# Attention loop of a one-core vision-transformer kernel: the value product of an iteration moved into the next iteration's score stage

## The chip, the cores and the metric

The kernel runs on one core of a Trainium2 chip. The metric is the device time of one execution in microseconds (us), lower is better.

## What is computed

The reference is a small vision tower on 32 images of 49 tokens: a patch embedding to 256 channels, one layer of linear attention with decay over 16 heads of 64 channels, and a mixture of 32 experts with two shared ones. The change lies in the attention alone:

```python
xn = _layer_norm(x, ln_gamma, ln_beta)
Q = (xn @ WQ.T + bQ).reshape(batch, seq_len, N_HEADS, D_HEAD)
K = (xn @ WK.T + bK).reshape(batch, seq_len, N_HEADS, D_HEAD)
V = (xn @ WV.T + bV).reshape(batch, seq_len, N_HEADS, D_HEAD)
gate = jax.nn.silu(xn @ Wg.T + bg).reshape(batch, seq_len, N_HEADS, D_HEAD)
alpha = jax.nn.sigmoid(alpha_logit)
def step(h, qkv):
    q, k, v = qkv
    h = alpha[None, :, :, None] * h + k[:, :, :, None] * v[:, :, None, :]
    o = jnp.einsum('bhi,bhij->bhj', q, h)
    return (h, o)
...
o = o * gate
y = o.reshape(batch, seq_len, D_INNER) @ WO.T + bO
```

The kernel does the recurrence as attention without a softmax: keys and queries are scaled with powers of the decay, their products are masked to the causal pairs of one image, and the masked products weight the values.

## The kernel before, in words

All tokens (1568) are held in four blocks of 392, and the 1024 inner channels in eight chunks of 128 (two heads). The attention runs over 32 iterations `it`, one for each chunk and block; a loop of three passes holds eight iterations each (`turn`), and the last eight are written out. Every engine has its own list of instructions in a fixed order, and they meet at semaphores alone. In one iteration:

- TensorE (`turn` under `block.tensor`): `score(it)` multiplies scaled keys and queries, in three widths of result rows: four products of 80 keys (`far(g, 2)`), then eight of 34 and 48 keys (`near(g, 2)`, `far(g, 1)`), then twelve of 32 and 16 keys. Then `project(it + 1)`: keys, queries, values and gates of the next iteration, each six matmuls of 128x392 (three passes of high and low parts over two halves of the 256 channels, lines 424 to 426), into banks 0 to 3. Then `mix_values(it)`: eight products of masked scores with values (line 550), 64 result rows each, into bank 5. Then `turn_values(it + 1)`: four transposes of the next values (line 510) into bank 4. A product of f32 operands in `score` and `mix_values` shows as two records in the trace; each with its weight load.
- VectorE: `mask_scores(it)` (line 919, two instructions), `scale_keys(it + 1)` (line 888, four), `scale_queries(it + 1)` (lines 900 and 909, eight), `gate_heads(it)` (line 928).
- ScalarE: `values(it + 1)`, which copies the projected values out of bank 2 (line 1185), waits for the transposes, and copies them into `v_tok` (line 1188); then `gates(it + 1)` (line 1194), SiLU of bank 3, which also waits for `gate_heads(it)` (`s_og_done`).
- GpSimd splits the next chunk's weights into high and low parts, and SyncE loads them; neither list is touched.

The waits that matter: `score(it)` waits for the keys and queries of `it` scaled (`s_k_scaled`, `s_q_scaled`) and for the mask of `it - 1` (`s_masked`). `project` waits, matrix by matrix, until the last reader of its bank is done: `s_k_scaled`, `s_q_scaled`, `s_v_copied` and, for the gates, `s_gated`. `scale_keys` waits for `s_k_proj`, `scale_queries` for `s_q_proj`, `gate_heads` for `s_pv` of `mix_values` and for `s_gated`.

Of the kernel before, what the change touches and what calls it, by code (L numbers as in the profile page):

```python
# [46 lines left out]
BLOCKS = TOKENS // BT  # L47
# [22 lines left out]
STEPS = 2 * BLOCKS  # L70
PAIRS = (EXPERTS + SHARED) // 2
MATS = 4
# [9 lines left out]
def build(nc, patches, w_tok, w_qkvg, w_o, w_ffn, params, w_route, b_route, ident_d, causal_d,  # L82
          comb_rows, out):
    with ExitStack() as ctx:
# [3 lines left out]
        def sem(name):  # L88
            return ctx.enter_context(nc.semaphore(name))
# [24 lines left out]
        def cut(t, at, n):  # L114
            return t[:, at:at + n], at + n


        at = 0
        q_dec, at = cut(work, at, 2 * GROUPS * QCOLS)
        k_dec, at = cut(work, at, GROUPS * KCOLS)  # L120
        probs, at = cut(work, at, 2 * BT)
        v_ch, at = cut(work, at, BT)
        v_tok, at = cut(work, at, GROUPS * P)
        gate, at = cut(work, at, BT)
# [12 lines left out]
        at = 0  # L137
        y_ch, at = cut(work, at, KD * BT)
        h2_tok, at = cut(work, at, GROUPS * D)
        x3_tok, at = cut(work, at, GROUPS * D)  # L140
        x3_ch, at = cut(work, at, KD * BT)
        comb_sb, at = cut(work, at, BT)
        comb_sb = comb_sb[0:2 * EXPERTS, :]

        at = CH * TOKENS // 2
# [3 lines left out]
        h_ch, at = cut(og, at, KD * BT)  # L149
        z_tok, at = cut(og, at, GROUPS * D)  # L150
        xn_ch, at = cut(og, at, KD * BT)
# [4 lines left out]
        at = 0  # L156
        silu_g, weighted, hidden, comb = [], [], [], []
        for e in range(2):
            t, at = cut(og, at, BT)
            silu_g.append(t)  # L160
            t, at = cut(og, at, BT)
            weighted.append(t)
            t, at = cut(og, at, BT)
            hidden.append(t)
        for k in range(2):
            t, at = cut(og, at, 2 * BT)
# [5 lines left out]
        def xn_at(part, k, b):  # L172
            return xn[part][:, k * TOKENS + b * BT:k * TOKENS + (b + 1) * BT]
# [82 lines left out]
        s_masked = sem("masked")  # L256
# [49 lines left out]
        def weight_parts(w, cols):  # L306

            return w[:, 0:cols], w[:, cols:2 * cols]
# [111 lines left out]
        def _(pe):  # L420
            def three_pass(dst, terms):

                for k, (wh, wl, xh, xl, first, last) in enumerate(terms):
                    pe.matmul(dst, wl, xh, start=first, stop=False)  # L424
                    pe.matmul(dst, wh, xh, start=False, stop=False)  # L425
                    mm = pe.matmul(dst, wh, xl, start=False, stop=last)  # L426
                return mm
# [64 lines left out]
            def project(c, b, it, w, first=False, mats=range(MATS)):  # L492
                pe.wait_ge(s_chunk_split, 2 * (c + 1))
                pe.wait_ge(s_xn_split, b + 1)
                hi, lo = weight_parts(wbuf[w], CHUNK_COLS)
                ready = (s_k_proj, s_q_proj, s_v_proj, s_g_proj)
                for m in mats:
                    if not first:
                        pe.wait_ge((s_k_scaled, s_q_scaled, s_v_copied, s_gated)[m], it)
                    cols = [slice((m * KD + k) * P, (m * KD + k + 1) * P) for k in range(KD)]  # L500
                    three_pass(bank[m][:, 0:BT], [
                        (hi[:, cols[k]], lo[:, cols[k]], xn_at(0, k, b), xn_at(1, k, b), k == 0, k == KD - 1)
                        for k in range(KD)]).then_inc(ready[m], 1)

            def turn_values(it, first=False):
                pe.wait_ge(s_v_copied, it + 1)
                if not first:
                    pe.wait_ge(s_v_ready, it)
                for g in range(GROUPS):
                    mm = pe.transpose(bank[4][0:GT, g * P:(g + 1) * P], v_ch[:, g * GT:(g + 1) * GT], ident[:, :])  # L510
                mm.then_inc(s_v_turned, 1)

            def score(it):
                pe.wait_ge(s_k_scaled, it + 1)
                pe.wait_ge(s_q_scaled, it + 1)
                pe.wait_ge(s_masked, 2 * it + 2)
                dst = [bank[6 + g // 2][:, (g % 2) * 2 * GT:(g % 2 + 1) * 2 * GT].rearrange("p (h t) -> p h t", h=2)
                       for g in range(GROUPS)]

                def far(g, j):  # L520
                    k0 = SPAN_T * j
                    n_far = SPAN_TOKENS[j] if j else SPAN_T // 2
                    return pe.matmul(dst[g][0:FAR_KEYS[j], :, k0:k0 + n_far], k_far[j][:, g, :],  # L523
                                     q_dec[:, :, g * GT + k0:g * GT + k0 + n_far], start=True, stop=True)

                def near(g, j):
                    k0, n = SPAN_T * j, SPAN_TOKENS[j]
                    return pe.matmul(dst[g][k0:k0 + n, :, k0 + SPAN_T // 2:k0 + n], k_near[:, g, k0:k0 + n],  # L528
                                     near_queries(slice(0, P), slice(0, 2), j)[:, :, g, :], start=True, stop=True)

                for g in range(GROUPS):
                    far(g, 2)
                for g in range(GROUPS):
                    near(g, 2)
                    far(g, 1)
                for g in range(GROUPS):
                    near(g, 1)
                    far(g, 0)
                    mm = near(g, 0)
                    if g % 2:  # L540
                        mm.then_inc(s_scores, 1)

            def mix_values(it):
                pe.wait_ge(s_v_ready, it + 1)
                pe.wait_ge(s_og_done, it + 1)
                for g in range(GROUPS):
                    if g % 2 == 0:
                        pe.wait_ge(s_masked, 2 * it + g // 2 + 3)
                    for h in range(2):
                        mm = pe.matmul(bank[5][h * D_HEAD:(h + 1) * D_HEAD, g * GT:(g + 1) * GT],  # L550
                                       v_tok[0:GT, g, h * D_HEAD:(h + 1) * D_HEAD],
                                       probs[0:GT, (2 * g + h) * GT:(2 * g + h + 1) * GT], start=True, stop=True)
                mm.then_inc(s_pv, 1)

            def turn(q, last=False):
                for u in range(STEPS):
                    it = STEPS * q + u
                    score(it)
                    end = last and u == STEPS - 1
                    n = u + 1  # L560
                    if not end:
                        project(2 * q + n // BLOCKS, n % BLOCKS, it + 1, (n // BLOCKS) % 2)
                    mix_values(it)
                    if not end:
                        turn_values(it + 1)


            project(0, 0, 0, 0, first=True, mats=(0,))
# [8 lines left out]
            turn_z(BLOCKS - 1)  # L577
            pe.wait_ge(s_xn_read, 2 * BLOCKS)
            pe.wait_ge(s_zeroed, 1)
            with pe.Fori(0, CH // 2 - 1) as q:  # L580
                turn(q)
            turn(CH // 2 - 1, last=True)


# [167 lines left out]
        def _(dve):  # L752
# [16 lines left out]
            n = [0]  # L769
# [145 lines left out]
            def mask_scores(it):  # L915

                for k in range(2):
                    dve.wait_ge(s_scores, 2 * it + k + 1)
                    dve.tensor_tensor(  # L919
                        probs[0:GT, k * BT:(k + 1) * BT].bitcast(I32).rearrange("p (n t) -> p n t", n=4),  # L920
                        bank[6 + k][0:GT, 0:BT].bitcast(I32).rearrange("p (n t) -> p n t", n=4),
                        causal[0:GT, :].rearrange("p (o t) -> p o t", o=1).broadcast_to([GT, 4, GT]),
                        ALU.bitwise_and).then_inc(s_masked, 1)

            def gate_heads(c, b, it):
                dve.wait_ge(s_pv, it + 1)
                dve.wait_ge(s_gated, it + 1)
                dve.tensor_tensor(og_at(c, b), bank[5][:, 0:BT], gate, ALU.mult).then_inc(s_og_done, 1)

            def turn(q, last=False):  # L930
                for u in range(STEPS):
                    it = STEPS * q + u
                    mask_scores(it)
                    if not (last and u == STEPS - 1):
                        c = 2 * q + (u + 1) // BLOCKS
                        scale_keys(c, it + 1)
                        scale_queries(c, it + 1)
                    gate_heads(2 * q + u // BLOCKS, u % BLOCKS, it)
                    w = u // BLOCKS
                    if u % BLOCKS == 0 and not (last and w == 1):  # L940
                        fetch_biases(2 * q + w + 1, 1 - w)
# [7 lines left out]
            dve.wait_ge(s_res_done, BLOCKS)  # L949
            dve.memset(bank[6][:, 0:BT], 0.0).then_inc(s_masked, 1)  # L950
            dve.memset(bank[7][:, 0:BT], 0.0).then_inc(s_masked, 1)  # L951
            with dve.Fori(0, CH // 2 - 1) as q:
                turn(q)
            turn(CH // 2 - 1, last=True)
# [604 lines left out]
```

## Time and profile before

| | |
|---|---|
| median of 3 runs | 802.78 us (801.5 to 805.2) |
| profiled execution: own time | 801.63 us |
| profiled execution: span in the trace | 799.9 us |
| TensorE busy | 773.0 us, 97% of the span |
| VectorE busy | 508.1 us, 64% |
| ScalarE busy | 290.3 us, 36% |
| GpSimd busy | 255.7 us, 32% |
| mean granted TensorE clock | 0.994 |

The span is that of the program's instructions in the trace; the execution's own time is 1.7 us longer. The attention loop reaches from the first score product at 59.86 us to the start of the output projection at 301.51 us; the experts take the rest. Busy time of TensorE is modelled from the starts of its pipelined matmuls, so one with 100% may still be slower than need be; its speed is read from the distance of starts.

### The profile page before, as it was taken

What the parts mean: (1) busy time and instruction counts of PE and PEld (TensorE: products, weight loads), DVE (VectorE), ACT (ScalarE), POOL (GpSimd) and SP (SyncE); (2) the same over time, 40 slices, a digit from 0 to 9 for tenths busy, and PEclk for the clock granted to TensorE, in tenths of its full rate; (3) what the DMA queues carried; (4) which work ended last, traced back from release to release, by engine and by line L of the source; (5) the groups of instructions that cost most, each with busy time, mean ns of one, the idle gap of its engine ahead of it and who ended that gap; (6) DMA issues with size and microseconds to landing.
All of it is one profiled execution on the core that took longest, in us unless ns stands there. A gap on an engine that the chain in (4) does not pass through costs nothing.

```text
span 799.9 us, 16812 instructions
## 1 busy us (share of the span) xinstructions
PE 773.0 (97%) x5960; PEld 748.6 (94%) x5960; DVE 508.1 (64%) x1279; ACT 290.3 (36%) x567; POOL 255.7 (32%) x228
## 2 busy tenths in 40 slices
PE   6869999999999999998999999999999999999998
PEld 6759999999999999988999999999999999999997
DVE  5886767767777673489655555555555555555554
ACT  6562122122121225864333333333333333334332
POOL 5650220220214027715333333333333333333332
PEclk9999999999999999999999999999999999999999
DMA  7300000000003001001222232322322133322122
GB/s 264 131 27 2 27 18 11 26 4 23 0 0 106 2 2 40 1 2 46 86 100 101 64 106 107 103 64 96 100 100 100 64 106 105 104 70 90 61 61 100
DMA packets 25908, 52.37 MB, mean 65 GB/s; under 512 B 3344, under 2 KB 20624, under 8 KB 25872
## 3 DMA queue, kind: packets, MB, share of 16 engines
q1 hardware_dynamic: 25872, 51.90, 20.3%
q8 instruction: 22, 0.36, 0.2%
q14 instruction: 14, 0.11, 0.0%
HBM read 50.08 MB, written 1.81 MB: 65 GB/s over the span
## 4 chain that ended last, share of the span: by engine, by line
PE 86%; DVE 9%; ACT 1%; issue 1%; POOL 1%; DMA 1%; SPq 0%; DVEq 0%; ACTq 0%
PE bank L424 25%; PE bank L425 24%; PE bank L426 24%; PE bank L523 4%; PE bank L550 3%; PE bank L528 3%; PE bank L510 2%; DVE moving_parts L757 1%; DMA gated_heads<-in_w_tok 1%; DVE gated_heads L867 1%; DVE router L972 1%; POOL xn_lo L1392 1%; DVE small L844 0%; DVE router L984 0%; PE bank L457 0%
## 5 line engine op out<-in xcount | busy, mean ns | idle before, releaser
L1483 POOL TENSOR_TENSOR gated_heads<-gated_heads 128x392 f32<-128x392 f32 x128 | 132.0, 1032 | 274.5 <-ACT gated_heads L1304 274.3
L1069 DVE TENSOR_TENSOR gated_heads<-bank,gated_heads 128x392 f32<-128x392 f32 x136 | 76.7, 566 | 165.1 <-POOL gated_heads L1483 144.5
L424 PE MATMUL bank<-xn_hi,weights_even 128*128 128x392 f32 x416 | 144.4, 347 | 3.9 <-DVE gated_heads L1069 2.6
L425 PE MATMUL bank<-xn_hi,weights_even 128*128 128x392 f32 x416 | 141.8, 341 | 0.0
L426 PE MATMUL bank<-xn_lo,weights_even 128*128 128x392 f32 x416 | 141.0, 339 | 0.0
L424 PE MATMUL bank<-xn_hi,weights_odd 128*128 128x392 f32 x384 | 132.8, 346 | 0.6 <-DVE gated_heads L1069 0.6
L425 PE MATMUL bank<-xn_hi,weights_odd 128*128 128x392 f32 x384 | 130.8, 341 | 0.0
L426 PE MATMUL bank<-xn_lo,weights_odd 128*128 128x392 f32 x384 | 130.1, 339 | 0.0
L1304 ACT ACTIVATE gated_heads<-bank 128x392 f32<-128x392 f32 x136 | 67.4, 499 | 165.9 <-PE bank L426 165.8
L1309 ACT ACTIVATE moving_parts<-gated_heads 128x392 fp32r<-128x392 f32 x136 | 71.6, 529 | 98.8 <-DVE gated_heads L1069 98.8
L424 PEld LDWEIGHTS bank<-xn_hi,weights_even 128*128 128x128 f32 x416 | 78.1, 188 | 5.4 <-DVE gated_heads L1069 2.9
L426 PEld LDWEIGHTS bank<-xn_lo,weights_even 128*128 128x128 f32 x416 | 78.2, 188 | 0.0
L425 PEld LDWEIGHTS bank<-xn_hi,weights_even 128*128 128x128 f32 x416 | 78.2, 188 | 0.0
L1073 DVE TENSOR_TENSOR moving_parts<-gated_heads,moving_parts 128x392 fp32r<-128x392 f32 x128 | 72.0, 562 | 8.0
L424 PEld LDWEIGHTS bank<-xn_hi,weights_odd 128*128 128x128 f32 x384 | 72.0, 188 | 1.6 <-DVE gated_heads L1069 1.0
L426 PEld LDWEIGHTS bank<-xn_lo,weights_odd 128*128 128x128 f32 x384 | 72.1, 188 | 0.0
L425 PEld LDWEIGHTS bank<-xn_hi,weights_odd 128*128 128x128 f32 x384 | 72.0, 188 | 0.0
L1089 DVE TENSOR_TENSOR token_store<-bank,token_store 128x392 f32<-128x392 f32 x136 | 70.1, 557 | 1.0 <-PE bank L426 1.0
L1185 ACT ACTIVATE work<-bank,small 128x392 f32<-128x392 f32 x32 | 18.8, 588 | 129.1 <-PE bank L426 129.1
L523 PE MATMUL bank<-work 128*80 128x68 f32 (+2 forms) x768 | 60.6, 220 | 4.0 <-DVE bank L951 4.0
L919 DVE TENSOR_TENSOR work<-bank,causal 98x392 int32<-98x392 int32 x64 | 33.2, 561 | 46.3 <-PE bank L528 46.3
L888 DVE SCALAR_TENSOR_TENSOR work<-bank,channel_params,powers_k 128x64 f32<-128x64 f32 (+3 forms) x128 | 51.2, 463 | 16.6 <-PE bank L426 16.6
(147 smaller groups left out, 1379.9 us busy)
## 6 DMA issues: line engine op xcount, KB each, us to landing
gated_heads<-comb_dram SPq DMA_DIRECT2D x128, 196.0 KB, 3.3
weights_raw<-in_w_ffn SPq DMA_DIRECT2D x17, 768.0 KB, 5.7
weights_raw<-in_w_qkvg SPq DMA_DIRECT2D x8, 512.0 KB, 4.0
gated_heads<-in_patches SPq DMA_DIRECT2D x4, 588.0 KB, 6.3
gated_heads<-in_patches SPq DMA_DIRECT2D x4, 392.0 KB, 4.6
out_ch<-token_store SPq DMA_DIRECT2D x4, 392.0 KB, 2.3
weights_raw<-in_w_o SPq DMA_DIRECT2D x2, 512.0 KB, 5.8
gated_heads<-in_patches SPq DMA_DIRECT2D x4, 196.0 KB, 3.4
```

The costliest lines, as they stand in the source:

```text
L424: pe.matmul(dst, wl, xh, start=first, stop=False)
L425: pe.matmul(dst, wh, xh, start=False, stop=False)
L426: mm = pe.matmul(dst, wh, xl, start=False, stop=last)
L523: return pe.matmul(dst[g][0:FAR_KEYS[j], :, k0:k0 + n_far], k_far[j][:, g, :], q_dec[:, :, g * GT + k0:g * GT + k0 + n_far], start=True, s ...
L888: ins = dve.scalar_tensor_tensor(out=dst, in0=src[:, :, 0:n], scalar=par[:, bass.ds(PB + c, 1)], in1=table.rearrange("p (o t) -> p o t", o ...
L919: dve.tensor_tensor(probs[0:GT, k * BT:(k + 1) * BT].bitcast(I32).rearrange("p (n t) -> p n t", n=4), bank[6 + k][0:GT, 0:BT].bitcast(I32) ...
L1069: dve.tensor_tensor(hidden[e], bank[2 * e + 1][:, 0:BT], silu_g[e] if shared else weighted[e], ALU.mult).then_inc(s_hidden_done, 1)
L1073: dve.tensor_tensor(mov_at(b % 2, 2 * e + 1), hidden[e], mov_at(b % 2, 2 * e).bitcast(F32), ALU.subtract).then_inc(s_hid_lo, 1)
L1089: ins = dve.tensor_tensor(acc(b, m), bank[4 + 2 * (b % 2) + m][:, 0:BT], acc(b, m), ALU.add)
L1304: act.activation(silu_g[e], bank[2 * e][:, 0:BT], ACT.Silu).then_inc(s_silu_done, 1)
L1309: act.activation(mov_at(b % 2, 2 * e), hidden[e], ACT.Copy).then_inc(s_hid_hi, 1)
L1483: pool.tensor_tensor(weighted[e], silu_g[e], comb[b % 2][:, e * BT:(e + 1) * BT], ALU.mult).then_inc(s_weighted_done, 1)
```

## The change

`mix_values(it)` leaves its place behind the projections and is called inside `score(it + 1)`, between the products of 34 and 48 keys and those of 32 and 16. It now waits once for the whole mask of `it`, and no longer for each half. `turn_values(it + 1)` stands between the first two projections (keys, queries) and the last two (values, gates) of `it + 2`. For this, `score(0)` and the projection of iteration 1 are taken out in front of the loop, and a step of the loop is: `score(it + 1)` with `mix_values(it)` in it, keys and queries of `it + 2`, transposes of `it + 1`, values and gates of `it + 2`. On VectorE the mask of `it + 1` comes behind `gate_heads(it)`, and the mask of 0 in front of the loop. ScalarE's list is the same.

```diff
@@ TensorE
-            def score(it):
+            def score(it, mixed=True):
...
                 for g in range(GROUPS):
                     near(g, 2)
                     far(g, 1)
+                if mixed:
+                    mix_values(it - 1)
                 for g in range(GROUPS):
                     near(g, 1)
                     far(g, 0)
...
             def mix_values(it):
                 pe.wait_ge(s_v_ready, it + 1)
                 pe.wait_ge(s_og_done, it + 1)
+                pe.wait_ge(s_masked, 2 * it + 4)
                 for g in range(GROUPS):
-                    if g % 2 == 0:
-                        pe.wait_ge(s_masked, 2 * it + g // 2 + 3)
...
             def turn(q, last=False):
-                for u in range(STEPS):
+                for u in range(STEPS - 1 if last else STEPS):
                     it = STEPS * q + u
-                    score(it)
-                    end = last and u == STEPS - 1
-                    n = u + 1
-                    if not end:
-                        project(2 * q + n // BLOCKS, n % BLOCKS, it + 1, (n // BLOCKS) % 2)
-                    mix_values(it)
-                    if not end:
-                        turn_values(it + 1)
+                    score(it + 1)
+                    n = u + 2
+                    at = (2 * q + n // BLOCKS, n % BLOCKS, it + 2, (n // BLOCKS) % 2)
+                    ahead = not (last and u == STEPS - 2)
+                    if ahead:
+                        project(*at, mats=range(2))
+                    turn_values(it + 1)
+                    if ahead:
+                        project(*at, mats=range(2, MATS))
+                if last:
+                    mix_values(STEPS * q + STEPS - 1)
...
             pe.wait_ge(s_zeroed, 1)
+            score(0, mixed=False)
+            project(0, 1, 1, 0)
@@ VectorE
             def turn(q, last=False):
                 for u in range(STEPS):
                     it = STEPS * q + u
-                    mask_scores(it)
                     if not (last and u == STEPS - 1):
                         c = 2 * q + (u + 1) // BLOCKS
                         scale_keys(c, it + 1)
                         scale_queries(c, it + 1)
                     gate_heads(2 * q + u // BLOCKS, u % BLOCKS, it)
+                    if not (last and u == STEPS - 1):
+                        mask_scores(it + 1)
...
             dve.memset(bank[7][:, 0:BT], 0.0).then_inc(s_masked, 1)
+            mask_scores(0)
```

On TensorE, behind the projection of an iteration, the program before has these instructions (names as in the code; `work` holds keys, queries, masked scores and values; the brackets name the semaphores):

```order
L424 MATMUL bank<-xn_hi,weights_even 128x392 [waits gated]
...
L548 REGISTER_ALU [waits og_done,v_ready]
L550 MATMUL bank<-work 64x98 [waits masked]
L550 MATMUL bank<-work 64x98 x3
L548 REGISTER_ALU
...
L510 MATMUL bank<-identity,work 98x128 [waits v_ready,v_copied]
L510 MATMUL bank<-identity,work 98x128 x3
L516 ISA [waits q_scaled,k_scaled]
L523 MATMUL bank<-work 80x2x34 [waits masked]
```

In the changed program the same stretch, from the queries' projection to the next score products, reads:

```order
L424 MATMUL bank<-xn_hi,weights_even 128x392 [waits q_scaled]
...
L510 MATMUL bank<-identity,work 98x128 [waits v_ready,v_copied]
L510 MATMUL bank<-identity,work 98x128 x3
L424 MATMUL bank<-xn_hi,weights_even 128x392 [waits v_copied,xn_split,chunk_split]
...
L424 MATMUL bank<-xn_hi,weights_even 128x392 [waits gated]
...
L516 ISA [waits q_scaled,k_scaled]
L523 MATMUL bank<-work 80x2x34 [waits masked]
...
L523 MATMUL bank<-work 48x2x32
L548 REGISTER_ALU [waits og_done,v_ready]
L551 MATMUL bank<-work 64x98 [waits masked]
```

The value product no longer stands between the query projection and the next score, the transposes now stand one projection (values) ahead of the one that waits for `gated`, and the value product has moved behind the wait for `q_scaled`.

On VectorE, between the last query scaling of one iteration and the first key scaling of the next, the program before has:

```order
L909 SCALAR_TENSOR_TENSOR work<-bank,channel_params,powers_q 64x72
L928 ISA [waits gated,pv]
L928 TENSOR_TENSOR gated_heads<-bank,work 128x392
L918 ISA
L919 TENSOR_TENSOR work<-bank,causal 98x392 [waits scores]
```

and the changed program has:

```order
L915 SCALAR_TENSOR_TENSOR work<-bank,channel_params,powers_q 64x72
L934 ISA [waits gated,pv]
L934 TENSOR_TENSOR gated_heads<-bank,work 128x392
L924 ISA
L925 TENSOR_TENSOR work<-bank,causal 98x392 [waits scores]
```

The order of kinds in the steady loop is the same; what differs is that `pv` now comes from inside the score stage whose `scores` the mask behind it waits for.

## Rows read from the trace of the kernel before

**Rows 1.** The page, 40 equal slices: TensorE busy, granted TensorE clock, both in tenths
```profile
PE   6869999999999999998999999999999999999998
...
PEclk9999999999999999999999999999999999999999
```

**Rows 2.** Windows, iterations 1 to 30: us, busy time (count) PE PEld DVE ACT POOL, PEclk
```profile
69.20:298.22 229.02, 229.02 (x2762) 211.67 (x2761) 167.76 (x458) 49.90 (x90) 40.29 (x33) 1.00 0.06 19
```

**Rows 3.** Timeline of one iteration, TensorE (start us, length us, engine, line)
```profile
223.81 0.45 PE L424 MATMUL bank<-xn_hi,weights_odd 128*128 128x392 f32 x1
...
228.02 0.34 PE L426 MATMUL bank<-xn_lo,weights_odd 128*128 128x392 f32 x1
228.29 0.89 PE L550 MATMUL bank<-work 98*64 98x98 f32 x16
229.12 0.64 PE L510 MATMUL bank<-identity,work 128*98 128x128 f32 x4
229.59 0.72 PE L523 MATMUL bank<-work 128*80 128x68 f32 x8
...
230.83 0.22 PE L528 MATMUL bank<-work 128*32 128x32 f32 x1
...
231.43 0.45 PE L424 MATMUL bank<-xn_hi,weights_odd 128*128 128x392 f32 x1
```

**Rows 4.** Timeline of the last records of the value product; its durations
```profile
228.68 0.51 PE L550 MATMUL bank<-work 98*64 98x98 f32 x8
...
L550 PE MATMUL bank<-work x512: 247/248/299, 67.9 to 301.3; 98*64 98x98 f32 x171
```

**Rows 5.** Timeline of the same iteration, VectorE
```profile
225.19 1.60 DVE L888 SCALAR_TENSOR_TENSOR work<-bank,channel_params,powers_k 128x64 f32<-128x64 f32 x4 [0.48 <-PE bank L426]
...
228.46 0.70 DVE L909 SCALAR_TENSOR_TENSOR work<-bank,channel_params,powers_q 64x64 f32<-64x64 f32 x3
...
229.34 0.57 DVE L928 TENSOR_TENSOR gated_heads<-bank,work 128x392 f32 x1 [0.18 <-PE bank L550]
...
231.29 1.04 DVE L919 TENSOR_TENSOR work<-bank,causal 98x392 int32<-98x392 int32 x2 [1.39 <-PE bank L528]
```

**Rows 6.** Timeline of the same iteration, ScalarE
```profile
229.79 0.60 ACT L1188 ACTIVATE work<-bank 98x512 f32<-98x512 f32 x1 [1.88 <-PE bank L510]
...
230.29 0.58 ACT L1194 ACTIVATE work<-bank,small 128x392 f32<-128x392 f32 x1
```

**Rows 7.** Timeline of iteration 4: last query scaling, first score product, next projection
```profile
91.17 0.70 DVE L909 SCALAR_TENSOR_TENSOR work<-bank,channel_params,powers_q 64x64 f32<-64x64 f32 x3
...
92.15 0.32 PE L523 MATMUL bank<-work 128*80 128x68 f32 x2
...
94.01 0.44 PE L424 MATMUL bank<-xn_hi,weights_odd 128*128 128x392 f32 x1
```

**Rows 8.** Iteration 3: projection start and key scaling; register operations of the key scaling
```profile
86.38 0.45 PE L424 MATMUL bank<-xn_hi,weights_odd 128*128 128x392 f32 x1
...
87.90 0.28 DVE L888 SCALAR_TENSOR_TENSOR work<-bank,channel_params,powers_k 128x64 f32<-128x64 f32 x1 [0.62 <-PE bank L426]
...
L888 DVEq FUSED_REGOPS  x36: 57/57/110, 64.8 to 240.9; - x36
```

**Rows 9.** Timeline: score(1) starts; then from score(31) to the output projection
```profile
69.20 0.78 PE L523 MATMUL bank<-work 128*80 128x68 f32 x8
...
298.22 0.72 PE L523 MATMUL bank<-work 128*80 128x68 f32 x8
...
299.92 1.04 DVE L919 TENSOR_TENSOR work<-bank,causal 98x392 int32<-98x392 int32 x2 [1.50 <-PE bank L528]
300.64 0.94 PE L550 MATMUL bank<-work 98*64 98x98 f32 x16 [0.51 <-DVE work L919]
301.51 0.45 PE L424 MATMUL bank<-moving_parts,weights_tok_out 128*128 128x392 f32 x1
```

**Rows 10.** Waits, 60 to 303 us: engine, line, what for, us in total, times, longest
```profile
PEld bank L550 <- issue: 8.5, 32, 0.6
```

## The prediction, made before the changed kernel was run

> **What bounds the kernel now.** I read the page first, then the windows, then the timeline of single iterations. In the loop TensorE never rests: over the thirty iterations from score(1) to score(31) it is busy 229.02 of 229.02 us at a granted clock of 1.00 [rows 2], so one iteration takes 229.02/30 = 7.634 us, and VectorE has only 167.76/30 = 5.59 us of work in each. That invites the reading "TensorE bound, so shorten TensorE". The timeline says how close the other loop is. One iteration on TensorE [rows 3]: the projection starts at 223.81 and its 24 matmuls follow each other every 0.18 us; the value product starts at 228.29, the transposes at 229.12, the next score at 229.59, the next projection at 231.43. VectorE beside it [rows 5]: it starts to scale keys at 225.19, 1.38 after the projection started, works without a pause to the last query scaling, which ends at 228.46 + 0.70 = 229.16 (3.97 us), and the score that needs these queries starts at 229.59, only 0.43 later. In iteration 4 the queries end at 91.17 + 0.70 = 91.87 and the score starts at 92.15, 0.28 later [rows 7]. So there are two loops of nearly equal length: TensorE's own list, and TensorE projection, VectorE scaling, TensorE score. The value product and the transposes fill exactly the time in which TensorE would otherwise wait for VectorE.
>
> **What the change takes off TensorE.** The value product writes 64 rows, the projections and transposes before and behind it 128 and 98. Its two edges cost time. The last projection matmul starts at 228.02 and the next could follow 0.18 later, at 228.20; the value product starts at 228.29: 0.09 lost [rows 3]. Its last eight records start from 228.68, last 0.51 in all and 0.247 each, so their last start is 228.94: four pairs with three steps in 0.26, 0.085 a pair [rows 4]. Its first four pairs take 0.39 for 4 x 0.085 = 0.34: 0.05 lost. The transposes come 0.18 behind its last pair instead of 0.085: 0.09 lost. Of the transposes' 0.47 us I take 0.44 as their own. In sum 0.26 us per iteration. Inside the score, next to products of 34 and 48 rows, the value product should cost 8 x 0.085 = 0.68 and no edge of its own, because the change of width from that part to the products of 32 and 16 is there already. The Trainium skill, page "TensorEngine Tiling (Array Packing)", section Key Properties, has the rule behind this: changing the tiling mode drains TensorE. Row and rule agree on the direction, and by the rule alone two drains fewer make the kernel faster; that is the second rival below.
>
> **What it does to the other loop.** The value product leaves the stretch between query projection and next score. TensorE's stretch from projection start to next score was 229.59 - 223.81 = 5.78; without the value product and its edges (0.09 + 0.83) it is 4.86. VectorE's is not shorter: 1.38 + 3.97 = 5.35 after the projection started, plus the handoff. So TensorE will stand at `s_q_scaled`, and the value product is queued behind that very wait. The period is now set by the chain
>
> - queries scaled to first score matmul: 0.28 [rows 7]. It is the nearest row, since TensorE arrives there just about when the wait ends; the wait is followed by a register operation and the mask's wait. The lower bound is 0.16: at 300.64 the value product starts that long behind the end of the first mask, 299.92 + 0.56 (half of 1.04 and the overlap) [rows 9].
> - score: 94.01 - 92.15 = 1.86 in that same iteration [rows 7]; lower bound 231.43 - 229.59 = 1.84 [rows 3].
> - value product inside it: 0.68 [rows 4]. Its three waits are long fulfilled, but the sequencer has to pass them, and it is no longer far ahead after the stop. Nothing in the trace shows this alone; the nearest is the issue idle before the value product, 8.5/32 = 0.27 [rows 10], which also holds the edge. I take 0, since the four 80-row pairs and the eight behind them give the sequencer over a microsecond to get ahead, and keep 0.27 as the upper bound.
> - projection start to key scaling: 1.38 [rows 3, 5]. In iteration 3 it is 87.90 - 86.38 = 1.52 [rows 8]: register operations for a new chunk or a new pass stand behind the wait. They are there in 36/4 = 9 iterations, the first of them before score(1), so 8 x 0.14 / 30 = 0.04 on average. They cost nothing before, since TensorE was the bound.
> - key and query scaling: 3.97 [rows 5].
>
> In sum 0.28 + 1.86 + 0.68 + 1.38 + 0.04 + 3.97 = 8.21 us, 0.58 more than 7.634. Over thirty iterations: +17.3 us. Score(1) itself does not move: at 69.20 nothing ahead of it has changed but the place of the loop's start.
>
> **What stays hidden.** `gate_heads` starts 0.40 behind the last value record (228.94 to 229.34) and takes 0.57 [rows 4, 5]. In the new place the last value record lies 0.18 + 0.60 (230.83 to 231.43) = 0.78 ahead of the projection [rows 3], so the gate runs from -0.38 to +0.19 and the mask, 1.04 long, to about +1.23; the key scaling can start at +1.38. The cover is 0.15 us thin: if it goes, every 0.1 costs 3 us. The bias fetch of every fourth iteration fits about. The transposes bring a new wait: ScalarE copies the values 0.30 behind the last transpose (229.12 + 3 x 0.11 = 229.45 to about 229.79) and starts the SiLU 0.50 later, which takes 0.58 [rows 6], and only then may the gates' projection start. With transposes at +2.25 and the values' projection at +2.69, last transpose at +2.58, the SiLU ends at about +4.00 and the gates start at +4.16 instead of +3.76: TensorE stops for 0.4 us, all behind it is the gates' projection, and TensorE is through at +5.2. Queries are ready at +5.35 and the score starts at +5.63 to +5.67, so this stall is covered by the other; 0.4 us less on VectorE and it would be the bound.
>
> **The end.** Before, score(31) starts at 298.22 and the output projection at 301.51: 3.29 us, in which the value product starts after half the mask [rows 9]. Now score(31) holds the value product of 30 (its last pair at +1.81), the gate runs from +2.21 to +2.78, the mask of 31 to +3.78, the whole of it is waited for, then 0.16 + 0.68 + 0.18: the output projection at +4.8. That is +1.5 us. The stages behind are the same and move by the sum.
>
> **Sum.** 17.3 + 1.5 = 18.8 us. The profiled execution took 801.63 us, so 820.4. The median of the runs is 1.15 us higher; with it the sum is 821.6. The clock should stay: at the start TensorE is busy only 6 or 8 tenths of a slice and the granted clock is at 9 all the same [rows 1].
>
> **Rivals.**
>
> 1. *The sequencer's waits are not hidden*, or the thin cover on VectorE breaks: 0.1 to 0.27 us more per iteration, 823.5 to 828.5. For it: the wait stop ahead of them. Against it: in iteration 4 a score that starts off the wait costs just 0.02 more than another.
> 2. *TensorE stays the bound* (other side: faster). Two edges fewer, 0.26 x 30 = 7.8 us, less the 1.5 at the end: 795.3. It decides if the scaling is done 4.86 - 0.28 = 4.6 us after the projection start rather than 5.35, that is with 0.75 us less on VectorE. Nothing on its list gets shorter, so what speaks for it is only VectorE's idle share; the tiling rule above points here.
> 3. *The new gate wait binds alone*: TensorE from projection start to score 4.86 + 0.4 = 5.26, plus 1.84 + 0.68, is 7.78, +0.15 x 30 + 1.5 = 6.0 us: 807.6, or with a stall of 0.3 as short as 804.6. It needs the scaling faster by 0.35 us, or most of the handoff to vanish.
>
> **Numbers.** A measurement of this kernel tells about 0.5% from no change, 4 us. Forecast 0.83; rival 1 0.08; rival 2 0.04; rival 3 0.05, of which 0.03 falls within 4 us and 0.02 above. So faster 0.04, same 0.03, slower 0.93. The range starts at the lower bounds of the terms, 0.16 + 1.84 + 0.68 + 1.38 + 3.97 = 8.03, +11.9 us and no loss at the end: 813.5; it ends near rival 1's 828.5. I give 813 to 828.
>
> **What would show it.** In the changed trace: TensorE idle ahead of the 80-row score products, released by the last query scaling, in thirty iterations; about 8.2 us from score to score; no idle time on VectorE but some 0.15 us ahead of the key scaling and short waits ahead of gate and mask; a wait of TensorE for the SiLU ahead of the gates' projection, 0.3 to 0.4 us; value records 0.085 apart. Wrong would be: a period under 7.7, or a key scaling that starts later than 1.38 after the projection (cover gone), or a score longer than 2.6 us (waits not hidden).

## The result and the profile after

The changed kernel takes 820.99 us (median of 4 runs, 819.21 to 821.16) against 802.28 us; the ratio is 1.0221, with a 95% interval of 1.0192 to 1.0251. It is slower by 18.7 us on the medians. The profiled execution took 819.21 us, 17.6 more than that of the kernel before.

The page of the changed kernel: TensorE is busy 95% instead of 97%, the clock is granted as before but for one slice [rows 1], and the chain that ended last has twice the share of VectorE, with lines that the kernel before does not have there: key scaling (L894) and query scaling (L906, L915).

```profile
span 817.4 us, 16815 instructions
PE 779.4 (95%) x5960; PEld 745.1 (91%) x5960; DVE 504.8 (62%) x1279; ACT 290.1 (35%) x567; POOL 255.4 (31%) x228
...
PE   6869999999999999999899999999999999999998
...
PEclk9989999999999999999999999999999999999999
...
PE 74%; DVE 18%; issue 3%; ACT 2%; POOL 1%; DMA 1%; DVEq 1%; SPq 0%; ACTq 0%
PE bank L424 21%; PE bank L425 20%; PE bank L426 20%; PE bank L523 5%; DVE work L894 4%; DVE work L915 3%; DVE work L906 3%; PE bank L551 3%; PE bank L528 3%; DVE moving_parts L763 1%; DMA gated_heads<-in_w_tok 1%; DVE gated_heads L873 1%; POOL xn_lo L1400 1%; ACT work L1202 1%; DVE small L850 0%
```

The same chain in the kernel before, by engine:

```profile
PE 86%; DVE 9%; ACT 1%; issue 1%; POOL 1%; DMA 1%; SPq 0%; DVEq 0%; ACTq 0%
```

The stretch that answers to [rows 2], from score(1) to score(31), by windows (us, busy time and count of PE, PEld, DVE, ACT, POOL, then PEclk, DMA share, GB/s):

```profile
68.37:313.78 245.41, 234.65 (x2760) 206.97 (x2761) 165.35 (x457) 49.84 (x90) 39.23 (x32) 1.00 0.06 18
```

The thirty iterations take 245.41 us, 8.180 us each instead of 7.634, and TensorE, which had no idle time, now has 10.76 us of it at a clock of 1.00.

One iteration on TensorE, in the order of [rows 3]; the first row's bracket says how long it was idle and for whom it waited. L551 is the value product, L510 the transposes:

```profile
232.72 0.79 PE L523 MATMUL bank<-work 128*80 128x68 f32 x8 [0.26 <-DVE work L915]
...
233.83 0.30 PE L551 MATMUL bank<-work 98*64 98x98 f32 x1
...
233.93 0.84 PE L551 MATMUL bank<-work 98*64 98x98 f32 x15
...
235.30 0.44 PE L424 MATMUL bank<-xn_hi,weights_odd 128*128 128x392 f32 x1
...
237.55 0.60 PE L510 MATMUL bank<-identity,work 128*98 128x128 f32 x4
237.91 0.42 PE L424 MATMUL bank<-xn_hi,weights_odd 128*128 128x392 f32 x1
238.17 0.34 PE L425 MATMUL bank<-xn_hi,weights_odd 128*128 128x392 f32 x1
...
239.32 0.45 PE L424 MATMUL bank<-xn_hi,weights_odd 128*128 128x392 f32 x1
...
240.89 0.50 PE L523 MATMUL bank<-work 128*80 128x68 f32 x4 [0.23 <-DVE work L915]
```

The score starts at 232.72, the value product lies in it, the projection starts at 235.30, the transposes at 237.55, the values' projection at 237.91, the gates' projection at 239.32, 1.41 behind the values' where the queries' projection takes 1.07 (236.48 to 237.55), and the next score at 240.89. VectorE in the same iteration, answering to [rows 5]:

```profile
234.93 0.57 DVE L934 TENSOR_TENSOR gated_heads<-bank,work 128x392 f32 x1 [2.44 <-PE bank L551]
235.41 1.03 DVE L925 TENSOR_TENSOR work<-bank,causal 98x392 int32<-98x392 int32 x2
236.36 0.16 DVE L841 TENSOR_SCALAR small<-channel_params 128x2 f32 x1
236.68 1.60 DVE L894 SCALAR_TENSOR_TENSOR work<-bank,channel_params,powers_k 128x64 f32<-128x64 f32 x4 [0.16 <-PE bank L426]
...
239.95 0.70 DVE L915 SCALAR_TENSOR_TENSOR work<-bank,channel_params,powers_q 64x64 f32<-64x64 f32 x3
```

Gate and mask reach to 236.44, 0.24 ahead of the key scaling, which starts at 236.68, 1.38 behind the projection. In one iteration of four, this one among them, the copy of two biases (L841) stands in between, so VectorE is idle for 0.16 of the 0.24. Keys and queries end at 239.95 + 0.70 = 240.65, 3.97 us later, and the score follows 0.24 behind them. ScalarE, answering to [rows 6]:

```profile
238.19 0.60 ACT L1196 ACTIVATE work<-bank 98x512 f32<-98x512 f32 x1 [6.51 <-PE bank L510]
238.68 0.58 ACT L1202 ACTIVATE work<-bank,small 128x392 f32<-128x392 f32 x1
```

The copy of the values starts as the transposes end (237.55 + 0.60), the SiLU ends at 239.26, and the gates' projection starts 0.06 later.

Who waited for whom (69 to 285 us; total us, times, longest):

```profile
DVE gated_heads L934 <- PE bank L551: 65.3, 27, 2.5
...
PEld bank L424 <- ACT work L1202: 10.8, 26, 0.4
PE bank L523 <- DVE work L915: 6.9, 23, 0.4
DVE work L894 <- PE bank L426: 6.5, 24, 0.4
```

TensorE waits for the last query scaling (L523 behind L915), its weight loads for the SiLU (L424 behind L1202, 0.42 us each), and VectorE, with 65.3 us of idle time ahead of the gate (2.4 us each), now has most of its rest in one place: from the end of the query scaling until the value product inside the score is done, 2.2 us into a score of 2.58. VectorE is idle a third of the stretch (busy 165.35 of 245.41) and sets its length all the same.

### The profile page after: what moved, and what is told of

The parts are those of the page before. It is cut to its first block, busy times and chain, and to the rows that moved or that the text cites. A ratio compares the mean times of both kernels' runs of the same rounds, so it can differ in the third digit from the quotient of the medians.

```text
span 817.4 us, 16815 instructions
## 1 busy us (share of the span) xinstructions
PE 779.4 (95%) x5960; PEld 745.1 (91%) x5960; DVE 504.8 (62%) x1279; ACT 290.1 (35%) x567; POOL 255.4 (31%) x228
## 4 chain that ended last, share of the span: by engine, by line
PE 74%; DVE 18%; issue 3%; ACT 2%; POOL 1%; DMA 1%; DVEq 1%; SPq 0%; ACTq 0%
PE bank L424 21%; PE bank L425 20%; PE bank L426 20%; PE bank L523 5%; DVE work L894 4%; DVE work L915 3%; DVE work L906 3%; PE bank L551 3%; PE bank L528 3%; DVE moving_parts L763 1%; DMA gated_heads<-in_w_tok 1%; DVE gated_heads L873 1%; POOL xn_lo L1400 1%; ACT work L1202 1%; DVE small L850 0%
## 5 line engine op out<-in xcount | busy, mean ns | idle before, releaser
L424 PE MATMUL bank<-xn_hi,weights_even 128*128 128x392 f32 x416 | 147.8, 355 | 5.1 <-DVE gated_heads L1077 2.6
L425 PE MATMUL bank<-xn_hi,weights_even 128*128 128x392 f32 x416 | 142.7, 343 | 0.0
L424 PE MATMUL bank<-xn_hi,weights_odd 128*128 128x392 f32 x384 | 135.8, 354 | 1.5
L425 PE MATMUL bank<-xn_hi,weights_odd 128*128 128x392 f32 x384 | 131.0, 341 | 0.0
L1196 ACT ACTIVATE work<-bank 98x512 f32<-98x512 f32 x32 | 19.1, 598 | 200.8 <-PE bank L510 200.8
L424 PEld LDWEIGHTS bank<-xn_hi,weights_even 128*128 128x128 f32 x416 | 78.7, 189 | 11.2 <-ACT work L1202 5.8
L424 PEld LDWEIGHTS bank<-xn_hi,weights_odd 128*128 128x128 f32 x384 | 72.1, 188 | 7.3 <-ACT work L1202 6.7
L523 PE MATMUL bank<-work 128*80 128x68 f32 (+2 forms) x768 | 64.0, 222 | 13.3 <-DVE work L915 8.1
L523 PEld LDWEIGHTS bank<-work 128*80 128x80 f32 (+2 forms) x768 | 53.1, 126 | 23.2 <-issue 23.2
L934 DVE TENSOR_TENSOR gated_heads<-bank,work 128x392 f32 (+1 forms) x32 | 18.1, 567 | 75.2 <-PE bank L551 75.2
```

## The experiments

Periods are (start of score(31) minus start of score(1)) / 30, each from one trace. The kernel before was run again beside each group of runs, with medians from 802.28 to 803.15 us; each ratio is to the one beside it. In e7 and e8 the last of the thirty periods holds one projection fewer; without it they have 7.270 and 7.271.

| run | median us | ratio to before, 95% interval | period us |
|---|---|---|---|
| before | 802.28 to 803.15 | | 7.634 |
| the change | 820.99 | 1.0221 (1.0192 to 1.0251) | 8.180 |
| e1 | 820.79 | 1.0229 (1.0211 to 1.0247) | 8.195 |
| e2 | 804.82 | 1.0024 (1.0013 to 1.0035) | 7.694 |
| e3 | 794.04 | 0.9896 (0.9879 to 0.9912) | 7.339 |
| e4 | 802.46 | 0.9988 (0.9975 to 1.0001) | 7.623 |
| e5 | 815.61 | 1.0162 (1.0138 to 1.0185) | 8.004 |
| e6 | 818.57 | 1.0193 (1.0173 to 1.0213) | 8.098 |
| e7 | 793.50 | 0.9878 (0.9859 to 0.9897) | 7.255 |
| e8 | 793.50 | 0.9879 (0.9859 to 0.9899) | 7.257 |
| e9 | 804.16 | 1.0017 (1.0006 to 1.0028) | 7.639 |

**e1: the wait for SiLU taken away, the rest of the change kept.**

```diff
-                        project(*at, mats=range(2))
+                        project(*at, mats=range(1))
                     turn_values(it + 1)
                     if ahead:
-                        project(*at, mats=range(2, MATS))
+                        project(*at, mats=range(1, MATS))
```

> The changed kernel with the transposes one projection earlier (behind the keys' projection, not behind the queries'), so that SiLU of the gates has two projections of time. Theory (the chain projection, key and query scaling, score sets the period): the 0.42 us wait for SiLU in every iteration goes away, but the wait for the scaled queries grows by as much; period 8.18 us as in the changed kernel, at most 0.1 more because the queries' projection ends 0.44 later (1.38 + 1.06 + 0.44 = 2.88 after the projection start, and the key scaling ends at 2.89); 820 to 824 us. Rival (the SiLU wait sets the period): 30 x 0.42 = 12.6 us less, about 808.

820.79 us and a period of 8.195: the wait for SiLU is gone from the trace and the time has not moved. TensorE's wait for the query scaling has taken its place (69 to 285 us, 6.9 us in the changed kernel):

```profile
PE bank L523 <- DVE work L915: 16.9, 24, 1.2
```

So the SiLU wait is covered in the changed kernel, and the value product's place makes the whole loss without it; that the transposes in e1's place cost nothing of their own is shown by e9 below.

**e2 to e4: the suspected chain made shorter.** In each, the loop over `SPANS` in `scale_queries` is left out, six instructions of eight, so the scores of the near keys are missing from the results of these three:

```diff
-                    dve.scalar_tensor_tensor(
+                    ins = dve.scalar_tensor_tensor(
                         out=q_dec[rows, h, 0:BT].rearrange("p (g t) -> p g t", g=GROUPS),
...
-                    for j in range(SPANS):
-                        table = tab_q[rows, bass.ds(c * QCOLS + GT + NEAR_OFF[j], NEAR_Q[j])]
...
-                                [D_HEAD, GROUPS, NEAR_Q[j]]), op0=ALU.add, op1=ALU.mult)
```

e2 has this on the changed kernel, e3 on e1, e4 on the kernel before.

> The changed kernel with six of the eight query scaling instructions left out (the near queries keep their zeros, so the scores of the near keys are left out of the result). Theory: the chain is 1.27 us shorter (key and query scaling 2.7 instead of 3.97), so it drops under TensorE's own list; the next bound is the list with the SiLU wait in it, 2.57 + 5.2 = 7.77 us a period, 0.41 less than 8.18: 808.7 us. Rival (TensorE's list is the bound, in the changed kernel too): no change, 821.

> Both edits: transposes behind the keys' projection and six query scaling instructions left out. Theory: neither wait is left, TensorE's list alone sets the period: 2.52 to 2.57 for the score with the value product, 4.86 for four projections and transposes, 7.38 to 7.43 us; about 797 to 799 us. Against the kernel before with the same instructions left out (e4) the difference is what the two edges are worth: 0.26 x 30 = 7.8 us less 1.4 at the end, 6.4. Rival (the edges cost nothing, the gaps are only how the trace shows them): e3 is 1.4 us above e4.

> The kernel before with the same six query scaling instructions left out, as the control of e2 and e3. Theory: TensorE's list set its period, so a VectorE that is 1.27 us faster changes nothing: 802 us, at most 1 us less (iterations in which the score starts 0.27 behind the queries). Rival (VectorE's chain was already the bound before): up to 30 us less.

The edit shortens key and query scaling from 3.97 to 2.77 us, by 1.20 and not by the 1.27 expected (in e4 the keys start at 202.74 and the queries end at 205.51). e4 says that the kernel before was bound by TensorE: 1.20 us less on VectorE in each iteration is worth nothing that can be measured. e2 says that the changed kernel is bound by VectorE: the same edit takes 16.2 us off it (12.3 were expected; the period came to 7.694 where 7.77 was put, and score(1), whose queries are shorter too, starts at 66.6 instead of 68.4). What is left in e2 is the SiLU wait, the only wait that the trace shows on TensorE or its weight loads in this stretch:

```profile
PEld bank L424 <- ACT work L1195: 11.6, 28, 0.4
```

e3 has neither, and the two edges that the change takes off TensorE show at last. Starts of score(1) and score(31) in e3:

```profile
67.88 0.78 PE L523 MATMUL bank<-work 128*80 128x68 f32 x8
...
288.06 0.72 PE L523 MATMUL bank<-work 128*80 128x68 f32 x8
```

and in e4:

```profile
69.95 0.72 PE L523 MATMUL bank<-work 128*80 128x68 f32 x8
...
298.64 0.72 PE L523 MATMUL bank<-work 128*80 128x68 f32 x8
```

220.18 and 228.69 us for thirty iterations, 0.284 us each, where the prediction took 0.26. The gain from the two edges is real; in the changed kernel TensorE spends it in waiting. On the medians e3 is 8.4 us below e4, and 3 to 5 us below its forecast: the 1.4 us that it too loses at the end are made up by a score(1) that starts 2 us earlier, and the period is 7.339 where 7.38 to 7.43 was expected.

**e5 and e9: the other half of the change alone.** The value product goes back out of the score, directly ahead of it and of its waits:

```diff
-                if mixed:
-                    mix_values(it - 1)
...
+                    mix_values(it)
                     score(it + 1)
```

e5 keeps the transposes behind the queries' projection, e9 puts them behind the keys', as in e1.

> The changed kernel with the value product taken out of the score and put directly ahead of it, ahead of the waits for keys and queries; the transposes stay between the projections. Theory: the value product covers the query scaling again, chain 0.24 + 1.84 + 1.38 + 3.97 = 7.43 us; but now nothing covers the wait for SiLU, 0.42 us, and the value product has both edges again: period 7.634 + 0.4 = 8.0 us, 30 x 0.4 = 12 us and up to 1.5 at the end over the kernel before: 814 to 816 us. Rival (moving the transposes costs nothing by itself, only the value product's place does): 802 to 804.

> e5 with the transposes behind the keys' projection instead of behind the queries'. Two things are asked. First, whether the 0.37 us a period that e5 has over the kernel before is the wait for SiLU: then it is gone here. Second, what the transposes cost TensorE in the new place: between projections the trace of e3 has them at 4.04 - 3.52 = 0.53 from the last matmul before to the first behind, less the 0.18 of an ordinary step: 0.35, where the kernel before pays 0.47 between value product and score. Theory: period 7.634 - 0.12 = 7.51 us, 3.6 us less, and 0.5 to 1.4 us more at the end, because the last value product now waits for the whole mask and for values copied late: 800 to 801 us. Rival (the cheaper transposes are only an effect of missing or modelled records): period 7.63, 803 to 804.

Starts of score(1) and score(31) in e5, and its wait for the SiLU:

```profile
71.15 0.78 PE L523 MATMUL bank<-work 128*80 128x68 f32 x8 [0.41 <-DVE work L914]
...
311.27 0.79 PE L523 MATMUL bank<-work 128*80 128x68 f32 x8
...
PEld bank L424 <- ACT work L1201: 10.8, 26, 0.4
```

e5 costs 240.12 - 229.02 = 11.1 us in thirty iterations, where its theory said 12, and e9 0.15 (its period is 7.639). Both lose another 0.8 at the end, from score(31) to the output projection. So the SiLU wait is worth 8.004 - 7.639 = 0.365 us a period where nothing covers it (e2 against e3: 7.694 - 7.339 = 0.355), and moving the transposes is harmless once two projections stand between them and the gates'. The second part of e9's theory fell: the rival gave 803 to 804, and 804.16 came. The cheap transposes of e3's trace are for the most part a matter of where a start is booked. TensorE in e9 around them:

```profile
171.28 0.34 PE L426 MATMUL bank<-xn_lo,weights_odd 128*128 128x392 f32 x1
171.46 0.60 PE L510 MATMUL bank<-identity,work 128*98 128x128 f32 x4
171.81 0.43 PE L424 MATMUL bank<-xn_hi,weights_odd 128*128 128x392 f32 x1
172.08 0.34 PE L425 MATMUL bank<-xn_hi,weights_odd 128*128 128x392 f32 x1
```

The first projection matmul starts only 0.35 behind the first transpose, but the next one follows it after 0.27 instead of 0.18. 0.35 + 0.09 is the 0.44 that the prediction used. Besides, a score directly behind the value product is no shorter for it: from its start to the projection e9 has 1.90 where e4 has 1.84.

**e6: the handoff.** 

```diff
+                pe.wait_ge(s_masked, 2 * it + 2)
                 pe.wait_ge(s_k_scaled, it + 1)
                 pe.wait_ge(s_q_scaled, it + 1)
-                pe.wait_ge(s_masked, 2 * it + 2)
```

> The changed kernel with the three waits at the head of a score in another order: mask first, then keys, then queries, so that no register operation stands behind the wait that ends last. Theory: the 0.24 us from the last query scaling to the first score product falls to the 0.10 that the eight written-out iterations show (their waits are on constants), 24 x 0.14 = 3.4 us less: 817.6. Rival (the 0.24 is the way of the semaphore): no change.

818.57 us, 2.4 us less than the changed kernel on the medians. The 95% intervals of the two ratios overlap, so the difference rests on the traces: 0.083 x 30 = 2.5 by the periods. The last query scaling and the first score product in e6:

```profile
231.01 0.70 DVE L915 SCALAR_TENSOR_TENSOR work<-bank,channel_params,powers_q 64x64 f32<-64x64 f32 x3
...
231.86 0.26 PE L523 MATMUL bank<-work 128*80 128x68 f32 x1 [0.15 <-DVE work L915]
```

0.15 (231.71 to 231.86) instead of 0.24, so part of the handoff was what stood behind the binding wait: the register operation and the mask's wait, which this run does not tell apart. The same in the last iterations of the changed kernel, which are written out and wait on constants; seven scores, 25 to 31, start there:

```profile
288.98 0.70 DVE L915 SCALAR_TENSOR_TENSOR work<-bank,channel_params,powers_q 64x64 f32<-64x64 f32 x3
...
289.78 0.26 PE L523 MATMUL bank<-work 128*80 128x68 f32 x1
```

0.10 there. In e6 these seven take 0.15 too, so the order that helps in the loop costs 0.05 outside of it. A period in the loop fell from 8.17 to 8.05, by 0.12, and a written-out one rose from 8.00 to 8.05: about 2.8 us less and 0.3 more, where the forecast of 3.4 had 24 times 0.14 and no cost. Why the order matters with constants stays open.

**e7 and e8: keep the saved edges, shorten the chain.** VectorE's idle time lies ahead of the gate, so the keys of the next iteration are scaled there. The keys' projection moves ahead of the score, and a second buffer (`rt`, free until the experts) holds every other iteration's scaled keys:

```diff
+        k_decs = [k_dec, rt[:, 0:GROUPS * KCOLS]]
...
-                    score(it + 1)
...
                     if ahead:
-                        project(*at, mats=range(2))
+                        project(*at, mats=range(1))
+                    score(it + 1, (u + 1) % 2)
                     turn_values(it + 1)
                     if ahead:
-                        project(*at, mats=range(2, MATS))
+                        project(*at, mats=range(1, MATS))
@@ VectorE
-                        scale_keys(c, it + 1)
-                        scale_queries(c, it + 1)
+                        scale_queries(2 * q + (u + 1) // BLOCKS, it + 1)
+                    if not (last and u >= STEPS - 2):
+                        scale_keys(2 * q + (u + 2) // BLOCKS, it + 2, u % 2)
...
             mask_scores(0)
+            scale_keys(0, 1, 1)
```

e8 adds the order of waits of e6.

> The changed kernel with the keys' projection of iteration it + 2 ahead of score(it + 1), a second buffer of scaled keys, key scaling behind the query scaling and ahead of the gate, and the transposes directly behind the score. Theory: keys are scaled while TensorE is in the score, where VectorE was idle; the chain is score 2.57, transposes 0.44, queries' projection 1.38, query scaling 2.46, 0.24 = 7.1 us, under TensorE's own 7.38 to 7.43; no SiLU wait either. 821 - 30 x 0.78 = 797.5 us, faster than the kernel before by 0.6%. Rival (the edges are worth nothing): 803 to 804.

> e7 with the order of waits of e6. Theory: in e7 TensorE's list is the bound and the queries are ready before it arrives, so the order of the waits is worth nothing: the same as e7 within 1 us. Rival (the chain is still the bound in e7): 3.4 us less than e7.

793.50 us, 0.9878 of the kernel before and 27 us under the changed one. Windows over e7's thirty periods, divided at score(30) (columns as above):

```profile
70.62:281.44 210.82, 210.82 (x2669) 203.08 (x2669) 162.60 (x442) 48.23 (x87) 39.26 (x32) 1.00 0.06 21
281.44:288.28 6.84, 6.39 (x88) 5.86 (x86) 5.56 (x15) 1.67 (x3) 0.31 (x1) 1.00 0.01 2
```

In the first 29 periods TensorE is busy 210.82 of 210.82 us, 7.270 us a period. The last one is shorter only because no keys' projection is left to stand ahead of score(31). VectorE in one of them, with the keys now ahead of the gate (L896 keys, L936 gate, L927 mask, L908 and L917 queries):

```profile
165.34 1.60 DVE L896 SCALAR_TENSOR_TENSOR router<-bank,channel_params,powers_k 128x64 f32<-128x64 f32 x4 [0.74 <-PE bank L428]
167.28 0.57 DVE L936 TENSOR_TENSOR gated_heads<-bank,work 128x392 f32 x1 [0.34 <-PE bank L553]
167.76 1.03 DVE L927 TENSOR_TENSOR work<-bank,causal 98x392 int32<-98x392 int32 x2
169.40 0.62 DVE L908 SCALAR_TENSOR_TENSOR work<-bank,channel_params,powers_q 64x392 f32<-64x392 f32 x1 [0.61 <-PE bank L428]
...
171.17 0.70 DVE L917 SCALAR_TENSOR_TENSOR work<-bank,channel_params,powers_q 64x64 f32<-64x64 f32 x3
```

The queries end at 171.87, and the next score starts at about 172.4 (165.13 + 7.26): there is slack, so e8's shorter handoff is worth nothing, as expected. e7 came out 4 us better than forecast: its period was put at 8.18 - 0.78 = 7.40 and is 7.270. Of these 0.13 us, 0.06 is what e3 too lay under 7.40, and 0.07 is what e7 has less than e3. A likely reason for the latter, argued from the rows and tested by no run alone: the forecast had priced the projection list as it stands in the kernel before, with its dear first matmul behind the 32-row products (0.45 long instead of 0.34 [rows 3]), and in e7 the transposes stand there.

## Why the prediction was right


**Which loop binds.** Right, and shown from both sides: shortening VectorE does nothing to the kernel before (e4) and takes 16.2 us off the changed one (e2), while the changed kernel's SiLU wait can go without a gain (e1).

**The size of the period.** Forecast 8.21, measured 8.180. Handoff and score with value product: forecast 0.28 + 1.86 + 0.68 = 2.82, measured 0.24 + (235.30 - 232.72 = 2.58) = 2.82. That the two agree so well is luck: the handoff is 0.04 shorter than forecast and the score 0.04 longer. A score that starts off the wait takes 2.58 where e3's, which does not wait, takes 2.51, so 0.07 more; the prediction had seen 0.02. Projection to key scaling 1.38, with 1.52 where registers are set, key and query scaling 3.97, all as before. The difference is mainly the seven score starts in the written-out iterations, whose handoff is 0.10. The prediction took one value for all thirty.

**The value product in the score.** 0.68 forecast; e3 has 2.51 from score to projection where e4 has 1.84, 0.67. It costs no edge of its own there, and its three waits are hidden: the first rival did not come.

**What the edges are worth.** 0.26 forecast, 0.284 measured between e3 and e4; in the changed kernel they bought nothing, as they were time in which TensorE then waited for VectorE. That the edge comes with the change from 128 to 64 result rows, and not with the waits ahead of the value product, is made likely by the transposes: they stand behind waits too, and follow the projection after the ordinary 0.18 (171.28 to 171.46 in e9 above). The Trainium skill (page "TensorEngine Tiling (Array Packing)", section Key Properties) says that a change of the tiling mode drains TensorE. The trace agrees with it in direction, with the 0.284 us for two edges; no run here shows the drain itself.

**The thin cover on VectorE.** Gate and mask end 0.24 ahead of the key scaling; forecast 0.15. It held but for one iteration, told of below. One of the signs that the prediction gave for VectorE did not come: it expected only short waits ahead of gate and mask, and the gate waits 2.4 us in each iteration. Its own figures ask for that: 5.59 us of work in a period of 8.21 leave 2.6 us idle.

**The SiLU wait.** 0.4 us forecast, 0.42 in the trace, 0.365 in the period where it is bare (e5 against e9), and covered in the changed kernel, as forecast. The prediction's rivals are summed from the profiled execution, without the 1.15 us that it adds to reach the median. The second's 795.3 and the third's 804.6 to 807.6 are nearly met by the kernels in which the chain is out of the way: the profiled execution of e3, which is without the SiLU wait, took 793.62, and that of e2, which has it, 803.04; both start score(1) earlier as well.

**The end.** +1.5 forecast, +1.4 measured, but the reason given, the wait for the whole mask, was not the one that ended last. The changed kernel from score(31) to the output projection:

```profile
313.78 0.76 PE L523 MATMUL bank<-work 128*80 128x68 f32 x8
...
316.34 1.03 DVE L925 TENSOR_TENSOR work<-bank,causal 98x392 int32<-98x392 int32 x2
317.01 0.60 ACT L1196 ACTIVATE work<-bank 98x512 f32<-98x512 f32 x1 [4.12 <-PE bank L510]
...
317.66 0.89 PE L551 MATMUL bank<-work 98*64 98x98 f32 x16 [0.69 <-ACT work L1196]
318.48 0.45 PE L424 MATMUL bank<-moving_parts,weights_tok_out 128*128 128x392 f32 x1
```

The mask of 31 ends at 317.37, and the value product starts at 317.66, behind the copy of the values, 317.01 + 0.60. The transposes of 31 come late, behind the score; the prediction had only the mask there. From score(31) to the output projection it is 318.48 - 313.78 = 4.70 us instead of 3.29.

**The sum.** 16.4 us in the thirty iterations (17.3 forecast), +1.4 at the end, +0.5 behind the loop and -0.8 ahead of it (score(1) at 68.37 instead of 69.20, which the prediction held fixed) make the 17.5 us between the two spans. The cause of the last two stays open; starts of score(1) lie between 66.6 and 71.2 us in the traces of this study, so the totals of two kernels can differ by a few us from that alone.

## What to carry to other kernels

An engine that is busy 100% of a stretch can still be one of two loops of nearly equal length; look for the other one by following a value around (projection, scaling, score) and compare the periods, before taking anything off the busy engine. Work that stands between a producer and the wait for its product is cover: if it moves behind that wait its whole length, here 0.68 us, is added to the chain that runs through the wait, and a few saved edges don't pay for it. Where the second engine has its idle time in one place, give it work there by a buffer more; here that turned a loss of 2.2% into a gain of 1.2%.

## What the runs showed that was not expected

The handoff from the last VectorE instruction to the first matmul is 0.24 us in the loop, where the waits are on registers, 0.15 with the binding wait put last, and 0.10 in the written-out iterations, with waits on constants. It shows only where the wait binds: e8 gains nothing over e7.

A start in TensorE's trace may be booked early: behind the fp32 transposes the first matmul starts 0.03 after the last transpose and the second 0.27 after the first (e9 above). Costs should be taken over the whole group, up to the second instruction behind it.

In iteration 25 of the changed kernel the copy of two biases, 0.16 us in six other iterations, took 0.86:

```profile
268.93 0.86 DVE L841 TENSOR_SCALAR small<-channel_params 128x2 f32<-128x2 f32 x1
```

and pushed the key scaling, and with it the period, out by 0.35 us (8.35 instead of 8.00). Iteration 25 is out by as much in e1 (8.34 against 8.00) and in e6 (8.39 against 8.05). What held the copy stays open. In the kernel before it took 0.16 there too, and about 1.4 us of idle time ahead of the mask follows it [rows 5], which would cover a long one.
